# A decoder layer on one core: a new order of the attention, projection and gate/up calls, and seven banks for the late down products

### Which function is being tuned?

```python
x = layernorm(x + attn(x, w_q, w_k, w_v, w_o))                 # scores, causal softmax, mix, w_o
x = layernorm(x + xattn(x, ctx, ctx, mask, Wq, bq, Wk, bk, Wv, bv, Wo, bo))
logits = x @ router_w.T                                        # top 2 of 8 -> dense_w[token, expert]
for e in range(8):
    h = silu(x @ w_gate[e].T) * (x @ w_up[e].T)
    out = out + dense_w[:, e:e+1] * (h @ w_down[e].T)
x = layernorm(x + out)
```

### What was edited?

The lists of TensorE, VectorE, ScalarE and GpSimd are written in another order, with other banks in the calls and other waits between them; the calls and their work stay the same. The fixed banks of the gate/up and down products change. Down products of the third chunk (from `LATE0` = 16 on) and of the last one go round seven banks in place of three and seven. Cut to its core; the other lists change in the same manner:

```diff
-        Y_BANK = [X0, T1, OC]
-        MAIN_BANK = [Y1, X1, OS, T0]
+        Y_BANK = [X0, OC, T0]
+        MAIN_BANK = [Y0, OS, X1, Y1]
...
-        LAST_BANK = [Y_BANK[(LAST * E + u) % 3] for u in range(3)] + MAIN_BANK
+        LATE0 = (NCH - 2) * E
+        LATE_BANK = [Y_BANK[(LATE0 + n) % 3] for n in range(3)] + MAIN_BANK
+
+        def down_bank(ce):
+            return Y_BANK[ce % 3] if ce < LATE0 else LATE_BANK[(ce - LATE0) % 7]
+
+        def last_bank(u):
+            return LATE_BANK[(E + u) % 7]
+
+        def combined_by(n):
+            return TB * (LATE0 + n + 1) if n < E else TB * LAST * E + n - E + 1
...
 # GpSimd
             round_ctx(0)
+            split_x(2)
+            split_x(3)
+            normalise(0, 0)
+            normalise(1, 0)
             round_ctx(1)
             split_cwk()
-            key_bias()
-            normalise(0, 0)
-            normalise(1, 0)
-            split_x(2)
...
 # TensorE, start
-            first_qk(4, T0)
-            pe.wait_ge(qk_first_a, 2)
+            first_qk(4, Y0)
             first_qk(5, X0)
-            score_s(0, 0, OS, Y0)
-            first_qk(6, Y1)
-            pe.wait_ge(qk_first_a, 3)
-            first_qk(7, T0)
-            next_qk(0, 2, T1)
-            project_v(0, 0, X1)
+            score_s(0, 0, Y1, T1)
+            first_qk(6, X1)
+            project_v(0, 0, OS)
+            pe.wait_ge(maxed["s"][0], 1)
+            first_qk(7, Y1)
+            next_qk(0, 0, T0)
...
 # TensorE, the first gate/up products (before: gate_up(0) behind project_out_s(7) and project_out_c(5))
-            project_out_s(7, Y1)
-            turn_x2(3, OS)
-            project_out_c(5, OC)
-            gate_up(0)
...
+            score_s(7, 1, Y0, OS)
+            pe.wait_ge(cat_done[1], 7)
+            turn("c", 0, 5, X0)
+            gate_up(0)
+            pe.wait_ge(v_evac[0], 8)
+            project_out_s(6, T1)
...
 # TensorE, the last output projection
-            gate_up(14)
-            project_out_c(7, OS)
-            gate_up(15)
+            gate_up(12)
+            project_out_c(7, T0)
+            gate_up(13)
...
             def down_product(c, e):
                 ce = c * E + e
                 pe.wait_ge(hid_done, (ce + 1) * FB)
-                wait(pe, combined, TB * (ce - 2))
+                if ce < LATE0 + 3:
+                    wait(pe, combined, TB * (ce - 2))
+                elif ce < LATE0 + 7:
+                    pe.wait_ge(hid_done, NCH * KB)
+                else:
+                    pe.wait_ge(combined, combined_by(ce - LATE0 - 7))
...
             def last_product(u, tb, e):
                 pe.wait_ge(hid_done, NCH * KB)
-                if u < 3:
-                    pe.wait_ge(combined, TB * (LAST * E + u - 2))
-                elif u >= len(LAST_BANK):
-                    pe.wait_ge(combined, TB * LAST * E + u - len(LAST_BANK) + 1)
+                pe.wait_ge(combined, combined_by(E + u - 7))
```

More of the change, by code:

```diff
@@ L388, in _ @@
             normalise(3, 0)
+            key_bias()
+            normalise(1, 1)
+            normalise(0, 1)
+            normalise(3, 1)
+            root(var1_done, pow1_done, mv1, 0)
+            normalise(2, 1)
+            own_k(0)
+            split_gu(0)
+            normalise(0, 2)
+            normalise(1, 2)
+            add_out_bias(0)
+            root(var1_done, pow1_done, mv1, 1)
+            split_gu(1)
+            add_out_bias(1)
             padded_v(0)
-            own_k(0)
             own_k(1)
[L392 to L396, removed]
-            own_k(2)
[L398 to L407, removed]
+            split_gu(2)
+            normalise(2, 2)
+            normalise(3, 2)
+            own_k(2)
             padded_v(1)
+            normalise(0, 3)
+            root(var1_done, pow1_done, mv1, 2)
+            add_out_bias(2)
             padded_v(2)
@@ L425, in _ @@
[L425 to L428, removed]
+            padded_v(3)
+            add_out_bias(3)
+            split_gu(5)
+            normalise(2, 4)
+            normalise(3, 4)
+            split_gu(6)
+            split_gu(7)
+            own_k(4)
+            normalise(0, 5)
+            normalise(1, 5)
+            root(var1_done, pow1_done, mv1, 4)
             root(var2_done, pow2_done, mv2, 1)
-            own_k(5)
-            root(var1_done, pow1_done, mv1, 4)
@@ L697, in _ @@
+            evac_turned("c", 0, 5, X0)
             exp("c", 2, 5)
-            evac_turned("c", 1, 5, Y0)
+            evac_turned("s", 0, 7, X1)
+            exp("s", 2, 7)
+            evac_turned("c", 1, 5, X0)
+            gate(1)
+            exp("s", 3, 7)
+            evac_cat(7, 0, T0)
+            evac_turned("s", 2, 7, OS)
+            evac_turned("c", 2, 5, X0)
             exp("c", 3, 5)
-            exp("s", 3, 7)
-            evac_turned("s", 0, 7, T1)
-            exp("s", 2, 7)
@@ L716, in _ @@
[L716 to L719, removed]
+            evac_oc(5, X1)
+            exp("c", 2, 6)
+            evac_turned("c", 0, 6, T0)
+            gate(3)
+            evac_turned("c", 1, 6, X0)
+            exp("c", 3, 6)
+            evac_turned("c", 2, 6, T0)
+            gate(4)
+            evac_turned("c", 3, 6, T1)
             exp("c", 0, 7)
-            gate(2)
             exp("c", 1, 7)
-            gate(3)
@@ L1056, in _ @@
+            evac_v(1, 1, X0)
+            evac_turned("s", 1, 1, OC)
+            evac_qk(1, 2, Y1)
+            lower_kc(0, OS)
+            reciprocal_s(3, 1)
+            residual1(0, X1)
+            group_max("s", 1, 2, Y1)
+            normalise_x1(0)
+            reciprocal_s(2, 1)
+            lower_kc(1, T1)
+            group_max("s", 0, 2, OC)
+            evac_qk(1, 0, X0)
+            evac_turned("s", 3, 1, X1)
+            evac_x1T(0, T0)
+            evac_v(2, 0, Y1)
             evac_qc(0, Y0)
-            evac_v(1, 1, OC)
@@ new lines, in _ @@
+            residual2(0, X1)
+            evac_turned("s", 3, 3, X0)
+            divide_c(1, T0)
+            reciprocal_s(0, 4)
+            group_max("s", 2, 4, Y0)
+            group_max("c", 2, 2, OS)
+            evac_ccatT(1, Y0)
+            evac_v(4, 0, Y1)
+            reciprocal_s(1, 4)
+            group_max("s", 3, 4, T1)
+            residual1(3, X0)
+            evac_qk(4, 0, X1)
+            normalise_x1(3)
+            evac_v(4, 1, OC)
+            evac_x1T(3, OS)
+            evac_qk(4, 3, X1)
@@ new lines, in _ @@
+            divide_c(4, Y1)
+            evac_x1T(6, X1)
+            hidden(1)
+            evac_qc(6, Y0)
+            evac_x2T(2, T1)
+            lower_qc(6, Y0)
+            reciprocal_s(3, 7)
+            group_max("c", 0, 6, OC)
+            evac_turned("s", 3, 7, OS)
+            evac_ccatT(4, T0)
+            group_max("c", 1, 6, Y0)
+            group_max("c", 2, 6, T1)
+            hidden(2)
+            residual2(4, Y0)
+            group_max("c", 3, 6, Y1)
+            residual1(7, OC)
@@ new lines, in _ @@
+            divide_c(5, Y0)
+            normalise_x1(7)
+            normalise_x2(4)
+            evac_logits(2, Y1)
+            evac_x1T(7, Y0)
+            hidden(3)
+            evac_qc(7, Y0)
+            lower_qc(7, Y0)
+            evac_ccatT(5, X0)
+            evac_x2T(3, T1)
+            hidden(4)
+            group_max("c", 0, 7, Y0)
+            group_max("c", 1, 7, T0)
+            residual2(5, X0)
+            evac_logits(3, OC)
+            group_max("c", 2, 7, Y1)
+            evac_x2T(4, T0)
@@ new lines, in _ @@
+            pe.wait_ge(qk_first_a, 4)
+            next_qk(0, 2, X1)
+            pe.wait_ge(v_evac[0], 1)
+            next_qk(0, 3, OS)
+            pe.wait_ge(v_evac[1], 1)
+            score_s(0, 1, OC, X0)
+            turn("s", 0, 0, T1)
+            project_cv(0, Y1)
+            pe.wait_ge(qk_evac[3], 1)
+            project_cv(1, OS)
+            turn("s", 1, 0, X1)
+            pe.wait_ge(maxed["s"][2], 1)
+            score_s(1, 1, OC, T0)
+            pe.wait_ge(turned_evac["s"][0], 1)
@@ new lines, in _ @@
+            score_s(1, 0, T1, Y0)
+            mix_s(0, 0, X0)
+            pe.wait_ge(cv_evac, 1)
+            turn("s", 2, 0, Y1)
+            pe.wait_ge(maxed["s"][1], 2)
+            turn("s", 3, 0, Y0)
+            pe.wait_ge(cv_evac, 2)
+            project_kc(0, OS)
+            project_v(1, 0, X1)
+            project_kc(1, T1)
+            pe.wait_ge(turned_evac["s"][3], 1)
+            next_qk(0, 1, Y0)
+            pe.wait_ge(cat_done[0], 1)
+            project_v(1, 1, X0)
+            pe.wait_ge(turned_evac["s"][2], 1)
@@ L1614, in _ @@
-            next_qk(1, 1, Y1)
-            turn("s", 1, 1, T0)
-            next_qk(1, 3, T1)
-            pe.wait_ge(turned_evac["s"][0], 2)
-            score_c(0, Y0, OS, OC, X0)
-            pe.wait_ge(qk_evac[1], 2)
-            mix_s(1, 0, Y1)
-            pe.wait_ge(qk_evac[0], 2)
-            turn("s", 2, 1, X1)
+            pe.wait_ge(maxed["s"][2], 2)
+            turn("s", 1, 1, OC)
```

(307 more changed lines are left out.)

945 lines of the change are left out of this document (329 added, 616 removed).

### What did one profiled run look like?

How to read it: one execution, slowest core, us unless ns; L and a number is a source line. 1 busy time by engine, 2 the same in 40 slices (tenths; PEclk the granted TensorE clock), 3 DMA queues, 4 the chain that set the end, 5 groups by cost and what they waited for, 6 DMA issues and landing times.

```text
span 239.3 us, 6960 instructions
## 1 busy us (share of the span) xinstructions
PE 229.1 (96%) x2274; PEld 205.8 (86%) x2274; DVE 194.4 (81%) x955; ACT 165.7 (69%) x546; POOL 100.9 (42%) x159
## 2 busy tenths in 40 slices
PE   6899999999999999999999899999999999999992
PEld 6889888887888979978869668797999999999992
DVE  1897799988788889998898985998989755766885
ACT  2769678898989898989989989489448333333000
POOL 3386966465533569808384863302400000100111
PEclk9999999999999999999999999999999999999998
DMA  5997000000000000000000004000000000000000
GB/s 181 358 360 285 9 0 1 4 0 4 3 1 3 0 5 0 3 4 0 4 0 4 0 3 178 0 3 3 1 3 0 0 4 0 4 22 0 22 25 23
DMA packets 6723, 9.10 MB, mean 38 GB/s; under 512 B 1056, under 2 KB 5280, under 8 KB 6304
## 3 DMA queue, kind: packets, MB, share of 16 engines
q1 hardware_dynamic: 4176, 7.09, 8.3%
q10 hardware_dynamic: 2512, 1.57, 2.2%
HBM read 8.14 MB, written 0.52 MB: 36 GB/s over the span
## 4 chain that ended last, share of the span: by engine, by line
PE 83%; DVE 6%; issue 4%; POOL 2%; DMA 2%; ACT 1%; POOLq 0%; SPq 0%; DVEq 0%; ACTq 0%
PE bank L1501 11%; PE bank L1410 10%; PE bank L1411 9%; PE bank L1412 9%; PE bank L1988 7%; PE bank L1483 7%; PE bank L1510 6%; PE bank L1551 6%; PE bank L1494 3%; PE bank L1519 3%; DMA raw<-in_wqT 2%; PE bank L1526 2%; PE bank L1438 2%; PE bank L1440 1%; PE bank L1439 1%
## 5 line engine op out<-in xcount | busy, mean ns | idle before, releaser
L500 ACT ACTIVATE probs_s<-masked_s,nmax_s 128x128 f32<-128x128 f32 x128 | 50.1, 395 | 2.1 <-PE bank L1501 1.1
L296 POOL TENSOR_TENSOR probs_s<-probs_s,rec_sum_s 128x512 f32<-128x512 f32 x32 | 33.2, 1040 | 38.8 <-DVE rec_sum_s L812 38.8
L503 ACT ACTIVATE probs_c<-masked_c,nmax_c 128x128 f32<-128x128 f32 x128 | 40.8, 397 | 1.2 <-DVE nmax_c L805 1.0
L561 ACT ACTIVATE silu<-bank 128x256 f32<-128x256 f32 x54 | 20.3, 387 | 30.0 <-PE bank L1412 28.3
L1410 PE MATMUL bank<-ctx_hi,gu_hi 128*128 128x256 f32 x128 | 38.5, 300 | 0.0
L1411 PE MATMUL bank<-ctx_lo,gu_hi 128*128 128x256 f32 x128 | 35.8, 279 | 0.0
L1412 PE MATMUL bank<-ctx_hi,gu_lo 128*128 128x256 f32 x128 | 35.7, 279 | 0.0
L805 DVE CUSTOM_DVE_ANT_0 masked_c<-bank,mask_add 128x128 f32<-128x128 f32 x128 | 29.3, 286 | 3.7 <-PE bank L1494 2.2
L805 DVE CUSTOM_DVE_ANT_0 masked_s<-bank,causal 128x128 f32<-128x128 f32 x128 | 29.2, 286 | 2.2 <-PE bank L1483 1.8
L479 POOL TENSOR_TENSOR mv<-mv,minus_half 128x1 f32<-128x1 f32 x8 | 4.3, 548 | 58.6 <-DVE mv L1352 58.6
L1410 PEld LDWEIGHTS bank<-ctx_hi,gu_hi 128*128 128x128 f32 x128 | 24.2, 189 | 0.5 <-issue 0.4
(11 more groups left out here) (165 smaller groups left out, 589.3 us busy)
## 6 DMA issues: line engine op xcount, KB each, us to landing
raw<-in_gateT SPq DMA_DIRECT2D x1, 1024.0 KB, 8.6
raw<-in_upT SPq DMA_DIRECT2D x1, 1024.0 KB, 11.7
down_sb<-in_down SPq DMA_DIRECT2D x1, 1024.0 KB, 4.8
raw<-in_wvT SPq DMA_DIRECT2D x1, 512.0 KB, 6.3
ctxT_all<-in_ctxT SPq DMA_DIRECT2D x1, 512.0 KB, 7.6
wo_sb<-in_woT SPq DMA_DIRECT2D x1, 512.0 KB, 6.2
masked_c<-in_mask ACTq DMA_DIRECT2D x1, 512.0 KB, 11.2
x_tok<-in_x ACTq DMA_DIRECT2D x1, 512.0 KB, 9.8
```

Source lines behind the costliest of these rows:

```text
L296: pool.tensor_tensor(probs_s[:, g % 2], probs_s[:, g % 2], spread(rec_sum_s[:, 4 * g:4 * g + 4], 2, S), ALU.mult).then_inc(normed[g], 1)
L500: last = act.activation(probs_s[:, g % 2, i, :], masked_s[:, g % 2, i, :], ACT.Exp, scale=-1.0, bias=nmax_s[:, h:h + 1], accum_out=rsum_s[ ...
L503: last = act.activation(probs_c[:, g % 2, i, :], masked_c[:, g % 2, i, :], ACT.Exp, scale=-1.0, bias=nmax_c[:, h:h + 1])
L561: act.activation(silu[:, i % NS, :], g, ACT.Silu).then_inc(silued, 1)
```

### How long did it take before?

| what | value |
|---|---|
| measured time, median of 3 | 240.61 us |
| time of the profiled execution | 241.12 us |
| its span | 239.3 us |
| TensorE matmuls busy | 229.1 us (96%), 2274 instructions |
| TensorE weight loads busy | 205.8 us (86%) |
| VectorE busy | 194.4 us (81%) |
| ScalarE busy | 165.7 us (69%) |
| GpSimd busy | 100.9 us (42%) |
| granted TensorE clock, mean | 0.997 |

### Faster or slower?

Change in run time: -2.6%.

The kernel now takes 234.31 us (median of 4 runs, 234.02 to 234.70) against 240.64 us before (240.35 to 241.06). The ratio is 0.9737, with a 95% interval of 0.9715 to 0.9758: 6.3 us less. Its profiled execution took 234.46 us with a span of 232.6 us.

The account below looks back on a forecast made before the run. It took attention to be held by TensorE, ScalarE and VectorE waiting for each other in turn. From 240.6 us it subtracted 2.0 us for the front and 0.4 us for the tail: 238.2 us, range 234.0 to 242.6.

Parts of the forecast that it names:

- the front: Everything before the late down products: start and attention, where reordering calls was to gain about 2 us.
- the second term: The gain of about 2 us from a better order of the calls through start and attention.
- The front holds an estimated 20 us of start and stretched issue, and a better order takes about 2 us of it.: Start and attention: matmul prices sum to about 214 us, TensorE ends at 234.8 us; reordering gains about 2 us.
- rough sum of prices: Whole kernel: 2274 matmuls at per-kind prices of 0.042 to 0.111 us, about 214 us in all.
- ScalarE, 94% busy from 40 to 80 us, allows little there.: Attention stretch: ScalarE, busy 37.54 us from 40 to 80 us, limits the front's gain to about 2 us.
- A full spread of the down products saves at most 0.4 us.: Tail: 128 matmuls take 15.05 of 15.13 us, with one 0.25 us combine wait; at most about 0.4 us saved.
- The case for slower: Late evacuations stall TensorE (1 us) and two 0.67 us products follow the last project_out_c: 243 us; slower has chance 0.27.

### Why was the prediction right in direction and too small?

It forecast 238.2 us, a gain of 2.4 us; the measured gain is 6.3 us, to 234.31 us, at the lower edge of the range. Going round seven banks with the late down products was to bring 0.4 us, and the new order of the calls ahead of them ("the front") about 2 us. The step that failed is the size of the second term: the front brought about 5.6 us (6.3 less 0.7 us for the banks), not 2.0 us. That gate/up products would fill gaps there was right.

**The main cause** of the gain is that the first gate/up products now stand between calls of attention where TensorE would wait for VectorE and ScalarE. The first stands at 128.3 us in place of 148.7 us. With all gate/up products of the new kernel moved five places later, and the attention calls left in their new order, 4.7 us of the 6.3 us were lost again; with two places, 2.1 us. TensorE's stalls between 130 and 170 us, worked out from the distances between matmul starts, were 4.2 us before, 1.4 us after, 2.7 us with two places and 5.6 us with five. A product of 6 matmuls costs 0.7 us where TensorE is saturated; in a place where a transpose waited for the layer norm it cost 0.07 us. With five places TensorE's last transpose of attention started at 164.71 us with 11 products ahead of it, in the new kernel at 164.79 us with 16: the five early products cost attention no time. A part of the 4.7 us comes about in another way: the first ten products take two VectorE instructions each and the later ones one, and the shift pushed these into the crowded stretch at 160 to 165 us, beside 1.4 us of the stalls.

**"The front holds an estimated 20 us of start and stretched issue, and a better order takes about 2 us of it."** Real slack was there, but no working led from the 20 us to the 2 us. The 20 us came from a rough sum of prices that could not tell stalls from the start and from dear matmuls (it took 0.073 us for a score matmul of self attention; 16 of them in a row take 1.16 us, and without the last one's 0.28 us they start 0.058 us apart). The distances between starts tell the stalls: 10.8 us before, 5.1 us after. The Trainium skill ("Perfetto Trace Analysis", section "Identifying the Most-Contended Engine") says that TensorE's matmul busy share is a poor measure of how near it is to its limit, and names the busy share of weight loads as a better one. This trace agrees: between 130 and 170 us matmuls were busy for 38.16 of 40 us before, which looked full, while weight loads went from 32.12 to 35.61 us.

**"ScalarE, 94% busy from 40 to 80 us, allows little there."** This was true of that stretch and the wrong stretch to size the change by. Between 40 and 110 us the new order won 0.6 us. Between 110 and 170 us, where ScalarE had room (33.21 of 40 us from 130 on) and gate/up work was already possible, it won over 4 us. The prediction had named the earlier `gate_up(0)` as work that fills gaps, and did not count the gaps at its new place: the profile of before lists two waits of the x1 transposes for VectorE, 0.6 and 1.0 us, and one of 0.6 us for ScalarE, all between 119 and 168 us.

**A stall removed there is time won.** With the inverse root left out of the old kernel's first layer norm, the 0.69 us stall at 119 us vanished and the time fell by 0.7 us; the same cut in the new kernel gained nothing (ratio to before 0.9734, against 0.9737). The wait for the root was only 0.24 us of that, and no part of the longer stall of the other x1 transpose, at 135 us. VectorE's scaling of x1 took 1.05 and 1.21 us at these two places where it takes 0.34 us alone, and ended 0.08 us behind a GpSimd instruction that ran at the same time. The cut moved the first of them ahead of that instruction (0.34 us) and left the second at 1.21 us. In the new kernel the scaling takes 0.34 to 0.59 us each time. The prediction had no such term; how much of the gain it makes is open.

**"A full spread of the down products saves at most 0.4 us."** The mechanism was right, the size too small. The spread alone took the old kernel from 241.00 to 240.26 us. The prediction added the printed durations of three groups, 15.05 us; they contain the overlap of the matmuls at their ends. From the first start to the last end the 128 matmuls took 15.13 us before and 14.45 us with the spread. Nor does the bound of 0.4 us follow from its numbers, 15.13 - 15.05 = 0.08 us and a wait of 0.25 us.

**The case for slower** was that fewer products (13, not 15) stand ahead of the last attention projection, so that more follow it. More do, but attention itself ends sooner: that projection runs at 162.4 us, before at 169.9 us.

The parts are 4.7 us for the five earliest places, 0.7 us for the banks, and 6.3 - 4.7 - 0.7 = 0.9 us for the rest of the order, which no run isolated. The first two are uncertain by about 0.5 us each, and the banks were measured in the old order and the places in the new one, so the rest is no more than a remainder. The lead of 1.2 us that the new kernel has at 40 us can be part of it at most; with GpSimd's start put back in the old order the lead stayed and the time too (ratio 0.9740). The opposite test, the old attention order with early gate/up products, was not run, so it is not shown that the products would gain as much without the new order around them.

### What carries over to other kernels?

When a saturated phase follows one with waits on the same in-order engine, count the waits in the first by the distances between starts, and move independent calls of the later phase directly ahead of them. Judge each place by whether the other engines (here the gate on ScalarE and the product on VectorE) have room there, and size a tail by first start to last end, not by adding durations. Before a wait is named after what the code waits for, compare the other engine's instruction with its own duration elsewhere: here 1.21 us against 0.34 us told more than the semaphore. The Trainium skill ("Perfetto Trace Analysis", section "Optimization Strategy") says that kernels whose busiest engine changes with time can gain from interleaving their regimes; here it was worth 4.7 us of 240.6 us: TensorE shared the attention stretch with ScalarE (37.54 of 40 us busy from 40 to 80 us) and was the only full engine in the gate/up stretch (10.00 of 10 us, against 3.47 us of ScalarE and 6.00 us of VectorE).

### What did the runs show of the hardware?

Behind a call of another kind (attention or a down product) the first matmul of a gate/up product is followed by the second after 0.20 us (132.83 to 133.03 us above), while the others follow at 0.12 us. In the kernel before this is the median of 30 such places, against 0.117 us for the 98 others. A gate/up product put alone among other calls thus costs about 0.08 us more than one in a row of products. This did not outweigh the waits it filled.

TensorE shows no idle time where two matmuls start up to about 0.28 us apart, since a matmul is drawn 0.28 us long where matmuls start 0.11 us apart; a stall of up to about 0.17 us leaves no gap. In the kernel after, the profile lists a single TensorE wait, 2.2 us ahead of the first matmul, while the distances between starts still add up to 5.1 us of stalls.

VectorE's scaling of a 128x128 tile takes 0.34 us, and up to 1.21 us where GpSimd's 128x512 multiplication runs at the same time; GpSimd's took 1.03 to 1.04 us in these places. It is a matter of little: with the seven banks alone the same scaling started at 134.18 us, 0.10 us ahead of the GpSimd instruction, and took 0.34 us (GpSimd's 1.14 us); in the kernel before it started 0.08 us ahead and took 1.21 us. Why the two hold each other up, no run here shows.
